# A two-phase block (linear-projected attention, then linear attention with a quantized MLP): key exponentials formed in the turned layout, first steps and last tile reordered

## What was changed

The exponentials of the second phase's keys were taken from `CX` (channels on partitions, bias the row's maximum, sums accumulated by ScalarE), turned by eight transposes into two banks and copied out to `ET` by ScalarE. After the change TensorE multiplies a matrix of ones by a diagonal of the maxima, which spreads the maxima along the partitions in one bank of pair pb; VectorE adds that to the context that is loaded already turned, and ScalarE takes the exponential in place. A 129th column of ones in `CT` gives the sums. `CT` has two buffers. In the MLP, EG + 1 is multiplied with G ahead of U. The last tile's gate product goes ahead of the turning of the up rows, tile 14's down product goes to the end of step 16, and the last addition is split between GpSimd and VectorE, its store into two. In the first phase the merged products are made in step -2, the row sums in step -1, and the later constants and weight parts in step 0; the store and reload of batch 0's maxima are put earlier in SyncE's queue.

```diff
# first phase, SyncE's order
                 keys_in(s + 2)
                 messages_out(s, 2)
                 queries_out(s + 2, 1)
+                if s == -1:
+                    maxima_out(s + 1)
                 queries_in(s + 2, 0)
+                if s == -1:
+                    maxima_in(s + 1)
                 queries_in(s + 2, 1)
                 messages_out(s, 3)
                 messages_out(s, 4)
                 queries_in(s + 2, 2)
-                maxima(s + 1)
+                if s >= 0:
+                    maxima_out(s + 1)
+                    maxima_in(s + 1)
                 messages_out(s, 5)
                 messages_out(s, 6)
...
# first phase, TensorE
-            def setup_sums():
-
-                bank, full = project_bank("setup", "sums", 0)
-                pe.wait_ge(w_set, 6)
+            def merged_bias():
+                bank, full = project_bank("setup", "bias", 0)
                 for o in range(HC):
                     for c in range(CH):
-                        mm(bank[:, 2 * o:2 * o + 2], W1B[:, c, o * P:(o + 1) * P], BM[:, c, :], c == 0, c == CH - 1)
+                        last = mm(bank[:, 2 * o:2 * o + 2], W1B[:, c, o * P:(o + 1) * P], BM[:, c, :], c == 0, c == CH - 1)
+                last.then_inc(full, 1)
+
+            def setup_sums():
+
+                bank, full = project_bank("setup", "sums", 0)
                 for i in range(2):
+                    pe.wait_ge(w_set, (3, 6)[i])
                     for o in range(HC):
-                        at = 2 * HC * (i + 1) + 2 * o
+                        at = 2 * HC * i + 2 * o
                         for c in range(CH):
...
 
             def beat(s, k):
                 scores(s, k)
-                if s == -1 and k in TURNS:
-                    turn_maxima(s + 1, k - TURNS[0])
+                if s == -1 and k == TURNS[0]:
+                    for u in range(2):
+                        turn_maxima(s + 1, u)
+                    setup_sums()
                 maxima(*maxima_at(s, k))
                 if k % 2:
                     if k == 1:
                         pe.wait_ge(eye_in, 16)
                         value_bias()
                     beat(s, k)
+                    if s == -2 and k == 11:
+                        merged_products()
+                        merged_bias()
                     if s == SETUP and k == 7:
-                        merged_products()
-                    elif s == SETUP and k == 10:
-                        setup_sums()
-                    elif s == SETUP and k == 14:
                         setup_tops()
                 if s == -1:
                     pe.wait_ge(consts, CONSTS)
...
# first phase, VectorE's order
-                    if s == SETUP and k == 8:
+                    if s == -2 and k == 12:
+                        first_bias()
+                    elif s == -1 and k == 11:
                         setup_magnitudes()
-                    elif s == SETUP and k == 11:
+                        for c in range(CH):
+                            norm_stats(s + 3, c)
+                    elif s == -1 and k == 15:
+                        row_sums()
+                    elif s == SETUP and k == 5:
                         merged_constants()
-                    elif s == SETUP and k == 14:
+                    elif s == SETUP and k == 7:
                         layer_tops()
-                    elif s == SETUP and k == 15:
+                    elif s == SETUP and k == 9:
                         layer_units()
                         batch_scales(0)
-                    elif s == SETUP + 1 and k == 0:
+                    elif s == SETUP and k == 10:
                         layer_parts(W1)
-                    elif s == SETUP + 1 and k == 4:
+                    elif s == SETUP and k == 12:
                         layer_parts(W1_LOWER)
-                    elif s == SETUP + 1 and k == 6:
+                    elif s == SETUP and k == 14:
                         layer_parts(W2)
...
# tile phase: order of the banks
             for s in range(TILES + 2):
                 cur, prev, last = s < TILES, 1 <= s <= TILES, 2 <= s
                 if cur:
-                    yield from (("pa", "a", s, 2), ("pb", "e", s, 2), ("pv", "kv", s, 1))
+                    yield "pa", "a", s, 2
+                    if s == 0:
+                        yield "pb", "e", 0, 1
+                    yield "pv", "kv", s, 1
                 if last:
                     yield "pw", "qin", s - 2, 1
                 if prev:
                     yield "pb", "gate", s - 1, 2
-                if last:
+                if last and s != TILES:
                     yield "pw", "down", s - 2, 2
                 if prev:
-                    yield from (("pb", "up", s - 1, 2), ("pw", "gate", s - 1, 1))
+                    yield "pb", "up", s - 1, 2
+                if s + 1 < TILES:
+                    yield "pb", "e", s + 1, 1
+                if prev:
+                    yield "pw", "gate", s - 1, 1
                 if s + 1 < TILES:
                     yield "pb", "x", s + 1, 2
                 if cur:
                     yield "pv", "b", s, 3
                 if prev:
                     yield "pw", "up", s - 1, 1
+                if s == TILES:
+                    yield "pw", "down", s - 2, 2
                 if cur:
                     yield "pb", "t", s, 2
...
# tile phase, TensorE
                         last = mm(dsts[b][:, j * P:(j + 1) * P], src[:, c * P:(c + 1) * P], EYEH[:])
                     last.then_inc(fulls[b], 1)
 
-            def turn_e(t):
-                pe.wait_ge(ecx_done, t + 1)
-                turn_over(pb, pb_read, pb_full, "pb", "e", t, ECX)
+            def spread_maxima(t):
+
+                if t == 0:
+                    pe.wait_ge(consts, 4)
+                pe.wait_ge(diag_done, t + 1)
+                b = take(pb_read, "pb", "e", t)
+                mm(pb[b][:, 0:P], ONES[:], DIAG[:]).then_inc(pb_full[b], 1)
 
             def turn_x(t):
...
 
             def keys_values(t):
-                pe.wait_ge(ct_in, 16 * (t + 1))
-                wait_read(pb_read, "pb", "e", t, (0, 1))
+                pe.wait_ge(ecx_done, t + 1)
                 b = take(pv_read, "pv", "kv", t)
                 for c in range(NT):
-                    last = mm(pv[b][:, 0:P], ET[:, c, :], CT[:, c, :], c == 0, c == NT - 1)
+                    last = mm(pv[b][:, 0:P + 1], ET[:, c, :], CT[:, t % 2, c, :], c == 0, c == NT - 1)
                 last.then_inc(pv_full[b], 1)
 
...
                 cur, prev, last = s < TILES, 1 <= s <= TILES, 2 <= s
                 if cur:
                     identity(s, 0)
-                    turn_e(s)
+                    if s == 0:
+                        spread_maxima(0)
                     identity(s, 1)
                     keys_values(s)
                 if last:
                     turn_inner(s - 2)
                 if prev:
                     turn_q(s - 1, GATE_OF)
-                if last:
+                if last and s != TILES:
                     down(s - 2)
+                if s == TILES:
+                    gate_up(s - 1, GATE_OF)
                 if prev:
                     turn_q(s - 1, UP_OF)
+                if s + 1 < TILES:
+                    spread_maxima(s + 1)
+                if prev and cur:
                     gate_up(s - 1, GATE_OF)
                 if s + 1 < TILES:
                     turn_x(s + 1)
                     linear_attention(s)
                 if prev:
                     gate_up(s - 1, UP_OF)
+                if s == TILES:
+                    down(s - 2)
                 if cur:
                     turn_back(s)
...
# tile phase, ScalarE
             def exp_c(t):
-                act.wait_ge(cmax_done, t + 1)
-                if t:
-                    act.wait_ge(cinv_done, t)
-                    for k in range(2):
-                        b, n = place["pb", "e", t - 1, k]
-                        act.wait_ge(pb_full[b], n + 1)
-                nc.scalar.activation(ECX[:], CX[:], ACT.Exp, bias=CMAX[:], accum_out=CSUM[:]).then_inc(ecx_done, 1)
+                b, n = place["pb", "e", t, 0]
+                act.wait_ge(pb_read[b], n + 1)
+                nc.scalar.activation(ET[:], ET[:], ACT.Exp).then_inc(ecx_done, 1)
 
...
-
-            def copy_e(t):
-                if t:
-                    b, n = place["pv", "kv", t - 1, 0]
-                    act.wait_ge(pv_full[b], n + 1)
-                for k in range(2):
...
 
             act.wait_ge(consts, 2)
             high_x(0)
-            exp_c(0)
             for s in range(TILES + 2):
                 cur, prev, last = s < TILES, 1 <= s <= TILES, 2 <= s
                 if prev:
                     normed_bf16(s - 1)
                 if last:
                     quantized_inner(s - 2)
-                if cur:
-                    copy_e(s)
+                if s == 0:
+                    exp_c(0)
                 if s == 0:
```

(115 more changed lines are left out.)

75 lines of the change are left out of this document (37 added, 38 removed).

## The program it belongs to

```python
# x, ctx: (8, 256, 1024) f32; four residual updates
x = x + tanh(g_xattn[0]) * L0_xattn(layernorm(x), ctx)    # 16 heads, keys/values projected to 128 landmarks, merge + MLP
x = x + tanh(g_ffn[0])   * (layernorm(x) @ identity.T)    # 1024 x 1024
x = x + tanh(g_xattn[1]) * L1_xattn(layernorm(x), ctx, ctx)
x = x + tanh(g_ffn[1])   * L1_ffn(layernorm(x))           # dynamic int8-style quantization, gate/up 512 wide, down

def L1_xattn(q, k, v):                 # rows are channels (8 heads of 16), columns 1024 positions
    qh = softmax(qh, over the 16 channels of a head)
    kh = softmax(kh, over the 1024 positions)             # one maximum and one sum per channel row
    kvs = einsum('bnhd,bnhe->bhde', kh, vh)
    return einsum('bnhd,bhde->bnhe', qh, kvs)
```

## The kernel as it stood

| What | Value |
|---|---|
| median of the timed runs | 1226.02 us |
| profiled execution, its own time | 1225.64 us |
| its span in the trace | 1223.8 us |
| TensorE matmul busy | 1057.2 us (86%) |
| VectorE busy | 896.1 us (73%) |
| ScalarE busy | 562.8 us (46%) |
| TensorE busy from 60 to 200 us | 99.78 of 140 us |
| TensorE busy from 800 to 1120 us | 310.21 of 320 us, granted clock 1.00 |
| TensorE busy from 1200 to 1224 us | 10.72 of 24 us, granted clock 0.76 |
| in a tile step: GU from EG and GU on VectorE, once | 0.69 us |
| in a tile step at 1133.29 us: wait of TensorE for QI before the gate rows are turned | 0.52 us |
| spacing of two tile steps (turned context at 1124.51 and 1154.34 us) | 29.83 us |

### One profiled run, no edit

The page is one execution under the profiler, slowest core; times in us unless marked ns, Lnnn a source line. Parts: engine busy times, 40 slices in busy tenths (PEclk is TensorE's granted clock), DMA queues, the critical chain, the costliest instruction groups (busy, mean ns, idle before and its releaser), DMA issues. The chain is left out here.

```text
span 1223.8 us, 16430 instructions
## 1 busy us (share of the span) xinstructions
PE 1057.2 (86%) x5888; PEld 544.5 (44%) x5888; DVE 896.1 (73%) x1706; ACT 562.8 (46%) x814; POOL 326.4 (27%) x280
## 2 busy tenths in 40 slices
PE   4457777999999997969795888999999999999955
PEld 3324433444445453423232345555555555555532
DVE  6886588797988986666367245888888888888862
ACT  1125344555555544547661224444455445555541
POOL 3100022333333232233233101222323333322221
PEclk9678898999999998989998978999999999999987
DMA  6543545568584837645455141112221111111000
GB/s 204 146 159 119 156 138 176 164 203 235 163 258 153 261 103 136 195 124 170 151 201 131 53 147 52 70 69 76 82 82 73 69 70 69 70 69 70 36 18 34
DMA packets 77424, 151.56 MB, mean 124 GB/s; under 512 B 28768, under 2 KB 33504, under 8 KB 76320
## 3 DMA queue, kind: packets, MB, share of 16 engines
q1 hardware_dynamic: 63120, 95.73, 26.2%
q10 hardware_dynamic: 8352, 33.56, 8.1%
q0 software_dynamic: 5872, 21.24, 5.6%
HBM read 106.45 MB, written 44.04 MB: 123 GB/s over the span
## 5 line engine op out<-in xcount | busy, mean ns | idle before, releaser
L1123 DVE TENSOR_REDUCE NMAX<-pm 128x4 f32<-128x512 f32 x256 | 164.1, 683 | 76.8 <-PE pm L437 76.3
L767 ACT ACTIVATE PT<-ps,SCALE 128x512 f32<-128x512 f32 x256 | 161.0, 681 | 103.8 <-PE ps L437 102.7
L1592 PE MATMUL t_pa<-IT,t_XT 128*128 128x512 f16 x768 | 175.3, 386 | 1.7 <-DVE t_XT L1938 1.7
L437 PE MATMUL pm<-WU,IT 128*128 128x256 f16 x512 | 88.0, 289 | 43.9 <-DVE NMAX L1123 28.4
L1849 POOL TENSOR_TENSOR t_RSTD<-t_VE,t_MHALF 128x1 f32<-128x1 f32 x46 | 32.2, 699 | 319.1 <-DVE t_VE L1893 319.1
L1592 PEld LDWEIGHTS t_pa<-IT,t_XT 128*128 128x128 f16 x768 | 76.1, 99 | 88.7 <-issue 5.9
L437 PE MATMUL pw<-INV,W1MP 128*128 128x512 f16 x256 | 89.4, 390 | 12.6 <-DVE MSG L1154 12.6
L1762 ACT ACTIVATE t_XBF<-t_XB,t_NMR,t_RSTD 128x1024 bf16<-128x1024 f32 x16 | 19.8, 1240 | 169.8 <-DVE t_NMR L1897 169.8
L437 PE MATMUL ps<-IT,XA 128*128 128x512 f16 x256 | 80.4, 392 | 19.7 <-ACT PT L767 9.4
L437 PE MATMUL pw<-XW,W1P 128*128 128x512 f16 x384 | 94.8, 383 | 2.3 <-DVE XR L1171 2.3
L437 PE MATMUL pw<-HH,W2P 128*128 128x512 f16 x256 | 86.4, 386 | 8.9 <-DVE XR L1171 7.8
(11 more groups left out here) (300 smaller groups left out, 2051.1 us busy)
## 6 DMA issues: line engine op xcount, KB each, us to landing
head_messages<-MU SPq DMA_DIRECT2D x64, 256.0 KB, 3.4
WG<-in_ctx_t ACTq DMA_DIRECT2D x8, 1024.0 KB, 5.0
WD<-in_x ACTq DMA_DIRECT2D x8, 1024.0 KB, 6.4
q_parts<-WD SPq DMA_DIRECT2D x32, 256.0 KB, 2.6
IT<-q_parts SPq DMA_DIRECT2D x64, 128.0 KB, 3.0
XR<-in_x ACTq DMA_DIRECT2D x8, 1024.0 KB, 8.5
MSG<-head_messages SPq DMA_DIRECT2D x16, 512.0 KB
x<-XR ACTq DMA_DIRECT2D x16, 512.0 KB, 5.0
```

The lines of the kernel that those rows point to most:

```text
L437: return nc.tensor.matmul(dst, l, r, start=first, stop=last, **kw)
L767: nc.scalar.activation(PT[:, g % 2, 2 * j + e, :], ps[e][:], ACT.Exp, scale=SCALE[:, b % 3:b % 3 + 1]).then_inc(ps_read[e], 1)
L1123: nc.vector.tensor_reduce(NMAX[:, t:t + 2, 2 * p:2 * p + 2], pm[i][:].rearrange("p (t e k) -> p t e k", t=2, k=LAND), AX_X, ALU.max, negat ...
L1592: return nc.tensor.matmul(dst, l, r, start=first, stop=last, **kw)
```

## Measured

The kernel now needs 1.4% less time.

| | before | after |
|---|---|---|
| median of the timed runs | 1227.01 us (1225.44 to 1229.19) | 1209.82 us (1206.53 to 1214.23) |
| ratio after / before | | 0.9861, 95% interval 0.9824 to 0.9897 |
| profiled execution: its time, its span | 1225.64, 1223.8 us | 1206.53, 1204.6 us |
| TensorE matmul busy | 1057.2 us | 1052.4 us |
| VectorE busy | 896.1 us | 919.5 us |

The profiled execution of the kernel after is the quickest of its four. The time fell by 17.2 us in the medians, by 19.2 us between the two spans. The spans can be cut at products that both traces have: the first product of the maxima stage, the first scores, the first landmark product of step 1, the first merged product with INV, the first turned XN (where the tile phase starts, at 702.61 us in the kernel before and not near 740 us) and the turning back of tile 15.

What follows compares the result with a forecast made beforehand. The prediction took TensorE to bound the tile phase (busy 310.21 of 320 us), with first steps waiting on transfers and VectorE and the end one dependent chain. Sum: 1226 - 13 + 2 - 7 = 1208 us, 1195 to 1219 us in 8 of 10 cases.

Steps and rivals of the forecast that it cites:

- I estimate 13 us less: First steps: merged products (3.70 us) and sums (6.85 us) move into TensorE's waits, VectorE's waits around them go; 13 us less.
- 1 to 3 us for the maxima: First steps: 1 to 3 of the 13 us gained come from the earlier trip of the maxima.
- the waits for VectorE around the moved products: First steps: VectorE's waits around the merged products and sums go too; no size of their own.
- Sum about +0.1 us a tile: Tile steps: dropped transposes not gained back, about 1 us bank wait, spreading adds 0.1 us; 2 us more in all.
- the eight dropped transposes: Tile steps: the context's eight transposes, 1.04 us, go, 16 us over 16 tiles, but that isn't expected back.
- The chain to the gate rows: Tile steps: turning of the gate rows hangs on a VectorE chain, shortened by only the moved GU product's 0.69 us.
- The turning of XN: Tile steps: some 0.3 us of wait for XN goes.
- with the bank free in time: Tile steps: if the spreading product's bank were free in time, they would give 14 us instead, 1192 us.
- I take 7 us: End: tile 14's down product (5.72 us) leaves the path, waits return 2; clock up to 2, GU 0.7, split addition 1.2.
- The rival: Tile steps: VectorE's additional 1.6 us delays the gate-row chain, 2.5 us a tile or 40 us, about 1245 us; slower 0.06.

## Afterwards

### Why the total came out as forecast, and two of its terms did not

The forecast was 1208 us, from 13 us less in the first steps, 2 us more in the tile steps and 7 us less at the end. Measured were 1209.8 us (1227.0 before, ratio 0.9861, interval 0.9824 to 0.9897). Between the two traces the three terms are -22.9, +9.7 and -6.0 us. Two misses of 10 and 8 us cancelled, so that the total came out by luck.

**The main cause is the new order of the first phase.** With it alone, and the tile phase left as it was, the kernel took 1199.4 us against 1225.8 us (ratio 0.9782, 0.9743 to 0.9821). The changed tile steps take part of that back, by a wait of TensorE of 1.08 us a step for a bank.

**First steps: "I estimate 13 us less".** The forecast put the merged products and the row sums, moved out of step 0, into waits of TensorE in steps -2 and -1. That mechanism held. The merged products run in 3.60 us where TensorE had waited for the queries. Of the 6.99 us of row sums, some 5 are hidden in step -1: with the sums put back into step 0, step -1 was only 1.9 us shorter and step 0 8.3 us longer. Step 0 fell by 11.45 us with 11.9 us less of TensorE's work. The forecast took 10.55 us for these products and 1 to 3 us for the maxima that make their way through memory earlier. What was mis-sized is what it gave for VectorE: it expected the waits for VectorE around the moved products to go, and gave them no size of their own. One such wait is not near the moved products at all. In the kernel before, VectorE stood 4.20 us at the row statistics of a later batch, until its x had landed, with the maxima of batch 0 behind them in its queue; with the statistics put back in front, the rest of step -1 took 50.2 us in place of 46.6, and the kernel 1217.2 against 1229.0 us (a ratio 0.3% above the change's, with intervals that overlap). The other is step 1: VectorE was busy 39.15 of its first 39.60 us, and this stretch is now 33.29 us long. That is no clean gain, for with the weight parts put back there, step 1 was 5.3 us longer but step 0 3.3 us shorter.

These three stretches, from the first maxima product into step 1, took 153.25 us before and 131.86 us after. With one part undone they took 136.0 us (statistics), 137.0 us (sums) and 134.8 us (weight parts), which is 4.1, 5.1 and 2.9 us more. Four traces with nothing undone there lie between 131.7 and 133.5 us, so each of these figures can be 1.6 us too high. The other 9 us of the 21.4 were not separated; in them are the merged products (3.60 and 1.84 us), the earlier constants and the new order of SyncE's queue. That order was not undone by itself. In the kernel before, it held nothing up: the store of the maxima was issued at 87.87 us, 0.03 us after ScalarE had written them, and the twelve loads of the queries ahead of it were out by 87.37 us. After the change the store goes at 79.09 us and these twelve loads last until 86.8 us, so that in the old order the earlier maxima would have stood behind them. This is read from the two traces and not shown by a run. The 2.6 us before the first maxima product aren't to be counted: with the same code that product started between 44.2 and 47.1 us in the seven traces that have the new first phase.

**Tile steps: "Sum about +0.1 us a tile".** The forecast said that the eight dropped transposes (1.04 us) would not come back, as the product that spreads the maxima takes the bank whose content ScalarE has yet to copy. That is what the trace shows, a wait of 1.08 us in every middle step. With the product put into a bank of the idle pair, the wait vanished, a step went from 30.23 to 29.07 us and the kernel to 1190.1 us (ratio 0.9689, 0.9634 to 0.9743). The size was off: a step grew by 0.60 us (29.63 us before). From the turning of the up rows to the gate product it is 1.53 us more, where the forecast had 1.1. It put the wait at about 1 us, counted from the modelled end of the turning. From there 1.08 us were measured, and 1.24 us from when the next product could have started (in the kernel before it starts 0.15 us ahead of that end). It took the spreading as 0.1 us where 0.29 us pass from its start to the next product's. The chain to the gate rows shortened by 0.46 us and not by 0.69 us. In this chain VectorE had filled the time of GpSimd's root with the multiplication that was moved away, and now waits 0.44 us for that root. The turning of XN gave 0.43 us (0.3 forecast). The start of the tile phase weighed as well, which the forecast had not looked at: its step 0 is 1.9 us longer. But this stretch also varies by itself, as step 0 took 27.43 and 25.67 us in two traces with the tile phase of before.

The forecast also said that with the bank free in time the tile steps would give 14 us and the kernel would take 1192 us. With the bank free it took 1190.1 us, but again not by that sum: a middle step is 0.56 us shorter than before where 0.9 us were forecast, the tile phase up to the turning back of tile 15 is 9.3 us shorter, and the first steps make up the rest. Of these 9.3 us, 3.4 lie in step 1, where the granted clock stayed at 1.00 behind a wait and was 0.50 to 0.65 in the traces of the kernels before and after; no run ties that to the bank.

The Trainium skill, page "Perfetto Trace Analysis", section "Optimization Strategy", says that "the same gap repeating for a stretch of the kernel on the engine that should be saturated" can mean that there isn't enough SBUF or PSUM. The trace agrees in that the wait of 1.08 us came 11 times in 320 us. But PSUM was not short here, since a bank of another pair was free and took the wait away; only the assignment was wrong.

**The end: "I take 7 us".** It gave 6.0 us. Put back in the old order, the end took 4.7 us more, which leaves 1.4 us for the moved multiplication and the rest. The last down product ran in 3.63 us at a granted clock of 1.00, behind waits of TensorE of 1.69 and 1.03 us. Before the change it took 5.75 us at 0.62, behind waits of 5.95 and 0.75 us, and in the old order put back again 5.75 us at 0.62. The product that took the slow place is the gate product: 6.34 us at a granted clock of 0.56, 3.62 us in a middle step.

**The rival** that VectorE's added work would reach the chain (1245 us) did not come about: VectorE's new addition took 1.22 us, and VectorE still waited 1.58 us for the gate product behind it. With the bank's wait gone, 0.32 us of that margin were left. The 1245 us don't follow from the rival's own terms either: 40 us more in the tile steps, 7 less at the end and nothing from the first steps make 1259 us from 1226.

### What to carry to other kernels

When an operation is moved to make TensorE's work less, look up which bank it writes and who has to read that bank first; here the bank of one small product was worth 16 us in the middle steps, and the kernel with it moved took 1190 in place of 1210 us. In the start of a pipelined kernel, look at each engine's queue for an instruction that waits for a late load with urgent work behind it: it may cost as much as the products that one sets out to hide. And check a forecast by its terms, stretch by stretch: a total that fits can hold two errors, each half as large as the whole gain.

### What the runs showed of the hardware

- Products of two columns in f32 went at the pace of their weight loads, which were busy 6.9 of the 7.0 us. In step -1 32 such instructions took 6.99 us, 214 ns from one to the next, and a load of a 128x128 f32 weight 332 ns in the mean, at a granted clock of 0.50 (the 1.2 GHz level). In the middle tile steps, at a clock of 1.00, 16 f32 instructions of 129 columns took 1.95 us, 122 ns each, and their weight loads 191 ns in the mean; the loads overlap. The lines are from step -1.

```profile
L448 PE MATMUL pv<-ONES,MSG 128*128 128x2 f32 x32 | 7.0, 353 | 0.2 <-ACT NMT L772 0.2
L448 PEld LDWEIGHTS pv<-ONES,MSG 128*128 128x128 f32 x32 | 6.9, 332 | 0.5 <-ACT NMT L772 0.5
```

- The rounding of XI on VectorE (128x512) takes 0.49 us at the end, where GpSimd is idle, and 2.02 us in the middle steps, where GpSimd multiplies XS; it ends 0.3 us behind GpSimd's first product. The Trainium skill, page "SBUF — State Buffer", section "SBUF: two separate sides", says that VectorE, in an operation of a two-port mode or with two inputs in SBUF, and GpSimd share a pair of ports, which the one that starts first locks for its whole instruction. The trace agrees: GpSimd started first, 0.41 us ahead. The next two lines are from a middle step.

```profile
1112.42 2.14 POOL L1899 TENSOR_TENSOR t_XS<-t_XBF,t_IG 128x1024 f32<-128x1024 bf16 x1 [1.55 <-ACT t_XBF L1805]
...
1112.83 2.02 DVE L2105 TENSOR_SCALAR t_XI<-t_XI,t_RSC 128x512 f32<-128x512 f32 x1
```

- At one place of the tile phase's step 1, behind the same wait of 3.26 us, TensorE's granted clock was 0.50 in the kernel after and 1.00 in the one with the spread maxima in the idle pair. The turning of the gate rows took 1.04 and 0.62 us there, the gate product 5.53 and 3.62 us. A single trace's step can so differ by 2 to 3 us without a cause in the edit that a run here shows.

- The spread of one kernel's runs was larger than expected: the changed kernel's four runs lie between 1206.5 and 1214.2 us, and the long middle of the first phase, the same code in all, took from 499.6 to 506.4 us in the traces. Parts worth 3 to 5 us could be told from stretches of the trace only, and there to 1 or 2 us.
